# A gated graph layer on one core: the node stream cut into spans of 512 rows, three rounds of it behind the last quad, and zero rows from a wider source

**Trace summary.** The page is one execution under the profiler, slowest core; times in us unless marked ns, Lnnn a source line. Parts: engine busy times, 40 slices in busy tenths (PEclk is TensorE's granted clock), DMA queues, the critical chain, the costliest instruction groups (busy, mean ns, idle before and its releaser), DMA issues.

```text
span 1413.3 us, 19159 instructions
## 1 busy us (share of the span) xinstructions
PE 1218.8 (86%) x5619; PEld 831.8 (59%) x5619; DVE 1128.2 (80%) x3437; ACT 942.7 (67%) x1867; POOL 1048.0 (74%) x804
## 2 busy tenths in 40 slices
PE   7878888889888888888888888884599999999993
PEld 2224566666666666666666666663376767666672
DVE  8998999999999999999999999993145545454542
ACT  0005899998999999999998999994243434344340
POOL 8877777777677777777777677754188888888886
PEclk9988999999999999999999999997799999999997
DMA  9999899998999999999998999994578787777765
GB/s 307 363 367 350 267 302 303 307 307 251 301 301 301 304 309 305 300 302 311 302 298 253 304 298 301 301 294 80 165 126 144 130 144 131 144 140 134 143 102 56
DMA packets 168873, 348.04 MB, mean 246 GB/s; under 512 B 20960, under 2 KB 105920, under 8 KB 168768
## 3 DMA queue, kind: packets, MB, share of 16 engines
q1 hardware_dynamic: 96640, 268.78, 55.8%
q0 software_dynamic: 72128, 78.02, 33.3%
HBM read 163.21 MB, written 183.53 MB: 245 GB/s over the span
## 4 chain that ended last, share of the span: by engine, by line
DVE 44%; POOL 23%; issue 15%; DMA 13%; PE 2%; ACT 1%; SPq 0%; DVEq 0%; POOLq 0%; ACTq 0%
POOL out_rows L434 19%; DVE stats L802 11%; DVE hs L978 10%; DMA segment_sums<-row_now,add_idx 9%; DVE stats L809 3%; DVE high_hot L858 3%; DVE edge_a L988 3%; DVE equal L947 3%; DMA xs<-in_x 3%; DVE msg L970 3%; DVE low_hot L857 3%; POOL segment_sums L405 2%; DVE edge_a L983 1%; POOL look_now L395 1%; POOL xg L385 1%
## 5 line engine op out<-in xcount | busy, mean ns | idle before, releaser
L475 ACT ACTIVATE ps_u<-xs,shift,rstd 128x256 f32<-128x256 f32 x784 | 406.4, 564 | 76.8 <-PE ps_u L631 47.6
L405 POOL DMA_INDIRECT segment_sums<-row_now,add_idx x196 | 314.8, 1606 | 143.4 <-DMA segment_sums<-row_now,add_idx 83.1
L434 POOL DMA_INDIRECT out_rows<-xg,out_idx x196 | 317.2, 1618 | 91.0 <-issue 62.7
L802 DVE BATCH_NORM_STATS2 stats<-xs 128x6 f32<-128x256 f32 x784 | 268.7, 409 | 3.7 <-DMA xs<-in_x 3.7
L978 DVE TENSOR_TENSOR hs<-ps_u,xs 128x512 f32<-128x512 f32 x392 | 258.3, 679 | 12.8 <-PE ps_u L636 12.7
L385 POOL DMA_INDIRECT xg<-in_x,dst_i x196 | 216.1, 1103 | 59.6 <-issue 58.0
L395 POOL DMA_INDIRECT look_now<-slot_table,look_idx x196 | 194.1, 990 | 62.1 <-issue 55.5
L636 PE MATMUL ps_u<-lone_parts,all_ones 128*128 128x512 bf16 x392 | 143.4, 386 | 69.0 <-ACT ps_u L475 66.1
L1061 DVE TENSOR_SCALAR edge_a<-edge_a 128x1024 f32<-128x1024 f32 x49 | 35.6, 727 | 195.9 <-ACT edge_a L560 195.9
L664 PE MATMUL ps_f<-wf_s,edge_a 128*128 128x256 f32 x784 | 182.3, 386 | 0.0
L760 PE MATMUL ps_u<-wo_s,edge_b 128*128 128x256 f32 x784 | 179.1, 382 | 2.4 <-DVE xg L1078 2.4
(11 more groups left out here) (131 smaller groups left out, 1919.9 us busy)
## 6 DMA issues: line engine op xcount, KB each, us to landing
xs<-in_x SPq DMA_DIRECT2D x98, 1024.0 KB, 8.3
out_rows<-hs SPq DMA_DIRECT2D x98, 1024.0 KB, 5.3
segment_sums<-zeros SPq DMA_DIRECT2D x5, 5280.0 KB, 48.3
row_now<-segment_sums SPq DMA_DIRECT2D x49, 528.0 KB, 3.8
attr<-in_attr_t SPq DMA_DIRECT2D x49, 128.0 KB
xg<-in_x,dst_i POOLq DMA_INDIRECT x196, 5.7
look_now<-slot_table,look_idx POOLq DMA_INDIRECT x196
segment_sums<-row_now,add_idx POOLq DMA_INDIRECT x196
```

The lines of the kernel that those rows point to most:

```text
L405: pool.indirect_dma_start(sums[:, :], at(add_idx[:, q % RN, j:j + 1]), row_now[:, q % RN, j], None, compute_op=ALU.add).then_inc(added, 16)
L434: pool.indirect_dma_start(out[:, :], at(out_idx[:, q % 4, j:j + 1]), f_out_rows[:, q % 4, j], None, compute_op=ALU.add).then_inc(out_added ...
L475: ins = act.activation(ps_u[:, k, bass.ts(i, F)], xs[:, g % XS, a], ACT.Relu, bias=shift[:, q % 2, c:c + 1], scale=rstd[:, q % 2, c:c + 1])
L802: ins = dve.bn_stats(stats[:, q % 2, h * GA + a], xs[:, g % XS, a])
```

**Starting point.**

| | before |
|---|---|
| median of three runs | 1407.16 us (1406.83 to 1427.68) |
| profiled execution, its span | 1415.11 us, 1413.3 us |
| TensorE / VectorE / ScalarE / GpSimd busy | 86% / 80% / 67% / 74% |
| VectorE busy, 200 to 934 us | 720.79 of 734.00 us |
| GpSimd busy, 200 to 934 us | 547.11 of 734.00 us |
| granted TensorE clock in that stretch | 1.00 |
| DMA share and rate in that stretch | 0.99, 299 GB/s |
| chain of waits: VectorE, GpSimd, issue, DMA | 44%, 23%, 15%, 13% |
| zeroing of the sums, five stores, to landing | 48.3 us each |

**Computes.**

```python
h = jnp.maximum(_layernorm(x, axis=-1), 0.0)
# _L0_gnn_ref(h, rbf, dist_cut, idx_i=src, idx_j=dst, ...):
    h = x @ W_in2f
    Wij = ssp(rbf @ Wf1 + bf1) @ Wf2 + bf2      # ssp = softplus - log 2
    Wij = Wij * dist_cut
    x_ij = h[idx_j] * Wij
    m = jax.ops.segment_sum(x_ij, idx_i, num_segments=n_atoms)
    m = ssp(m @ Wo1 + bo1) @ Wo2 + bo2
    return x + m
x = x + _L0_gnn_ref(h, ...)
```

**Modification.** A group is 512 rows instead of 1024, one span with four rows a partition. Buffers hold the same number of rows (eight groups of `xs`, four of `hs`). Twelve light rounds have six banks instead of eight, and three late rounds of eight banks follow the last quad. Gathers are spread over 42 quads instead of 44. The zeroing reads four rows a piece from the last buffer of the ring of kept rows, and that buffer is used for rows only after the zero stores have landed. Two small sums of the statistics become one operation.

```diff
-GA = 8
-SPANS = 2
+GA = 4
-LATE = 2
-ROUNDS = QUADS + LATE // 2
-LIGHT = tuple(QUADS * (2 * i + 1) // (2 * LATE) for i in range(LATE))
+GB = GA // 2
+BANKS = GROUPS * GB
+FULL = 8
+LATE = 24
+ROUNDS = QUADS + LATE // FULL
+LIGHTS = LATE // GB
+LIGHT = tuple(2 + (QUADS - 2) * (2 * i + 1) // (2 * LIGHTS) for i in range(LIGHTS))
...
-XS, HS, XG, RN, EN = 4, 2, 21, 4, 2
-GATHER_QUADS = QUADS - 5
+XS, HS, XG, RN, EN = 8, 4, 21, 4, 2
+GATHER_QUADS = QUADS - 7
...
+        zero_rows = row_now[:, RN - 1].rearrange("p j f -> p (j f)")
...
-            return dram[base:base + GR, :].rearrange("(s p a) f -> p s (a f)", s=SPANS, p=P)
+            return dram[base:base + GR, :].rearrange("(p a) f -> p (a f)", p=P)
+        def banks_in(r):
+            return FULL - GB if r in LIGHT else FULL
+        def first_bank(r):
+            return FULL * r - GB * sum(1 for q in LIGHT if q < r)
...
-                sp.dma_start(sums[n * rows:(n + 1) * rows, :].rearrange("(p a) f -> p a f", a=ZERO_A),
-                             zeros[:, :].unsqueeze(1).broadcast_to([P, ZERO_A, ROW])).then_inc(sums_zeroed, 16)
+                sp.dma_start(sums[n * rows:(n + 1) * rows, :].rearrange("(p a j) f -> p a (j f)", a=ZERO_A // JT, j=JT),
+                             zero_rows[:, 0:JT * ROW].unsqueeze(1).broadcast_to([P, ZERO_A // JT, JT * ROW])).then_inc(sums_zeroed, 16)
...
             def keep_rows(q):
                 if q >= RN:
                     act.wait_ge(added, (q - RN + 1) * 64)
+                if q == RN - 1:
+                    act.wait_ge(sums_zeroed, 16 * ZERO_STEPS)
+                    act.wait_ge(trash_zeroed, 16)
...
-                dve.tensor_tensor(st_sum[:, :], me, mo, ALU.add)
-                dve.tensor_tensor(st_b[:, :], stats[:, q % 2, :, 2], stats[:, q % 2, :, 5], ALU.add
+                dve.tensor_tensor(st_two[:, :, :], stats[:, q % 2, :, 1:3], stats[:, q % 2, :, 4:6], ALU.add
                                   ).then_inc(small_step, 1)
...
             def combine(q, n):
-                g, a = first_group(q) + n // 4, 2 * (n % 4)
-                if n % 4 == 0 and g >= HS:
+                bank = first_bank(q) + n
+                g, a = bank // GB, 2 * (bank % GB)
+                if bank % GB == 0 and g >= HS:
                     dve.wait_ge(out_stored[g % HS], 16 * (g // HS))
-                dve.wait_ge(lone_added, 4 * g + n % 4 + 1)
+                dve.wait_ge(lone_added, bank + 1)
```

More of the change, by code:

```diff
@@ L19 @@
 OVERLAP = GROUPS * GR - ATOMS
-LATE = 2
-ROUNDS = QUADS + LATE // 2
-LIGHT = tuple(QUADS * (2 * i + 1) // (2 * LATE) for i in range(LATE))
+GB = GA // 2
[5 more added lines that the diff above has]
+LIGHT = tuple(2 + (QUADS - 2) * (2 * i + 1) // (2 * LIGHTS) for i in range(LIGHTS))
+assert len(set(LIGHT)) == LIGHTS and FULL * ROUNDS == BANKS + LATE
 LOW, HIGH = 256, 392
@@ L43 @@
 BAND = 32
-assert GROUPS == 2 * QUADS and LOW * HIGH > ATOMS and SUM_ROWS == P * ZERO_STEPS * ZERO_A and HC <= P
+assert GROUPS == 4 * QUADS and LOW * HIGH > ATOMS and SUM_ROWS == P * ZERO_STEPS * ZERO_A and HC <= P
 def build(nc, x, src_cols, dst_cols, attr_t, weight_cols, w_in, wf1, bf1, wf2, bf2, wo1, bo1, wo2, bo2, out):
@@ L139, in build @@
         all_ones = sb("all_ones", [P, P], bf16)
-        zeros = sb("zeros", [P, ROW])
         eps_col = sb("eps_col", [P, 1])
@@ L162, in build @@
         out_idx = sb("out_idx", [P, 4, JT], i32)
-        NS = 2 * GA + JT
+        NS = 2 * FULL + JT
         stats = sb("stats", [P, 2, NS, 6])
         st_a = sb("st_a", [P, NS])
-        st_b = sb("st_b", [P, NS])
         st_c = sb("st_c", [P, NS])
-        st_sum = sb("st_sum", [P, NS])
+        st_two = sb("st_two", [P, NS, 2])
         st_var = sb("st_var", [P, NS])
@@ L262, in group_rows @@
             base = g * GR - OVERLAP if g else 0
-            return dram[base:base + GR, :].rearrange("(s p a) f -> p s (a f)", s=SPANS, p=P)
[L265 to L272, removed]
+            return dram[base:base + GR, :].rearrange("(p a) f -> p (a f)", p=P)
[3 more added lines that the diff above has]
+            return FULL * r - GB * sum(1 for q in LIGHT if q < r)
         def has_bank(r, n):
-            return n < 4 * groups_in(r)
-        assert first_group(ROUNDS) == GROUPS
+            return n < banks_in(r)
         @block.sync
@@ L284, in load_x @@
             def load_x(g):
-                sp.dma_start(by_span(xs[:, g % XS]), group_rows(x, g)).then_inc(x_loaded[g % XS], 16)
+                sp.dma_start(flat(xs[:, g % XS]), group_rows(x, g)).then_inc(x_loaded[g % XS], 16)
             def load_attr(q):
@@ L299, in _ @@
             load(7, wo2_s[:, :, :], by_chunk(wo2))
-            load_x(0)
-            load_x(1)
+            for g in range(XS // 2):
+                load_x(g)
             load(8, bf1_c[:, :], bf1)
@@ L309, in _ @@
             load(6, wo1_s[:, :, :], by_chunk(wo1))
-            load_x(2)
-            load_x(3)
+            for g in range(XS // 2, XS):
+                load_x(g)
             sp.wait_ge(zero_made, 1)
@@ L314, in _ @@
                 rows = P * ZERO_A
-                sp.dma_start(sums[n * rows:(n + 1) * rows, :].rearrange("(p a) f -> p a f", a=ZERO_A),
-                             zeros[:, :].unsqueeze(1).broadcast_to([P, ZERO_A, ROW])).then_inc(sums_zeroed, 16)
-            spare_a = (OUT_ROWS - ATOMS) // 112
-            sp.dma_start(out[ATOMS:OUT_ROWS, :].rearrange("(p a) f -> p a f", a=spare_a),
-                         zeros[0:112, 0:F].unsqueeze(1).broadcast_to([112, spare_a, F])).then_inc(trash_zeroed, 16)
+                sp.dma_start(sums[n * rows:(n + 1) * rows, :].rearrange("(p a j) f -> p a (j f)", a=ZERO_A // JT, j=JT),
+                             zero_rows[:, 0:JT * ROW].unsqueeze(1).broadcast_to([P, ZERO_A // JT, JT * ROW])).then_inc(sums_zeroed, 16)
+            spare_a = (OUT_ROWS - ATOMS) // (56 * JT)
+            sp.dma_start(out[ATOMS:OUT_ROWS, :].rearrange("(p a j) f -> p a (j f)", a=spare_a, j=JT),
+                         zero_rows[0:56, 0:JT * F].unsqueeze(1).broadcast_to([56, spare_a, JT * F])
+                         ).then_inc(trash_zeroed, 16)
             sp.wait_ge(slots_made, 1)
@@ L331, in _ @@
             for r in range(ROUNDS):
-                for g in range(first_group(r), first_group(r + 1)):
+                ended = range(first_bank(r) // GB, first_bank(r + 1) // GB)
+                for g in ended:
                     if g == GROUPS - HS:
@@ L336, in _ @@
                             load_sums(q)
-                    sp.wait_ge(part_summed, 4 * (g + 1))
+                    sp.wait_ge(part_summed, GB * (g + 1))
                     if g == 1:
                         sp.wait_ge(out_stored[0], 16)
-                    sp.dma_start(group_rows(out, g), by_span(hs[:, g % HS])).then_inc(out_stored[g % HS], 16)
+                    sp.dma_start(group_rows(out, g), flat(hs[:, g % HS])).then_inc(out_stored[g % HS], 16)
                     if g + XS < GROUPS:
                         load_x(g + XS)
-                    if g == first_group(r) and r + 2 < QUADS:
+                    if g == ended[0] and r + 2 < QUADS:
                         sp.wait_ge(filt1_done, r + 1)
@@ L457, in norm_edges @@
                 for j in range(JT):
-                    c = 2 * GA + j
+                    c = 2 * FULL + j
                     ins = act.activation(h_rows[:, j], xg[:, q % XG, j], ACT.Relu,
@@ L463, in norm_stream @@
             def norm_stream(q, n):
-                g, k = first_group(q) + n // 4, n % KC
-                part = 4 * g + n % 4
+                bank = first_bank(q) + n
+                g, k = bank // GB, bank % KC
                 if n == 0:
                     act.wait_ge(norm_ready, q + 1)
-                if part < KC:
+                if bank < KC:
                     act.wait_ge(lone_opened, 1)
                 else:
-                    act.wait_ge(part_summed, part - KC + 1)
+                    act.wait_ge(part_summed, bank - KC + 1)
                 for i in range(2):
-                    a = 2 * (n % 4) + i
-                    c = (n // 4) * GA + a
+                    a, c = 2 * (bank % GB) + i, 2 * n + i
                     ins = act.activation(ps_u[:, k, bass.ts(i, F)], xs[:, g % XS, a], ACT.Relu,
@@ L529, in _ @@
                     first_exp(r)
-                if has_bank(r, 4):
-                    norm_stream(r, 4)
+                norm_stream(r, 4)
                 if r < QUADS:
                     copy_edges(r)
-                if has_bank(r, 5):
-                    norm_stream(r, 5)
+                norm_stream(r, 5)
                 if r < QUADS:
@@ L634, in add_lone @@
             def add_lone(q, n):
-                pe.wait_ge(stream_normed, 4 * first_group(q) + n + 1)
-                pe.matmul(ps_u[:, n % KC], all_ones[:, :], flat(lone_parts[:, :, :]), start=False, stop=True,
+                bank = first_bank(q) + n
+                pe.wait_ge(stream_normed, bank + 1)
```

(65 more changed lines are left out.)

**After the run.** Run time went up by 2.6%.

The changed kernel takes 1452.66 us as the median of four runs (1444.29 to 1469.71) against 1408.28 us before. The ratio is 1.0263, with an interval of 1.0144 to 1.0381: the kernel is slower, and whether by more than 2% is not settled. Runs more than 1.5% above the fastest of their kernel count in the medians of this text, but not in its ratios. The forecast was 1400 us.

The account below looks back on a forecast made before the run. GpSimd's adds into the segment sums were taken as the bound, not VectorE. Gains of 3 us (first add), 2 (gathers) and 5 (landings), less 3 for late traffic, made 7 us: 1400 us forecast, within 1382 to 1410.

Parts of the forecast that it names:

- The adds of GpSimd, not VectorE, set when the last stage starts: Adds into the segment sums, 17.5 us a quad, set the sums' load at 998.88; if they follow VectorE, gain near 28 us.
- nothing makes the adds shorter: GpSimd's adds: four adds, four lookups and a quad's gathers remain, and the landing wait, 4.94 us with the stream running.
- their landings get slightly shorter under a lighter stream: Adds into the segment sums: slightly shorter landings under a lighter stream, 5 us gained.
- a longer landing stood in it only beside the last 14 pairs: End of the adds: late traffic beside the last adds, 3 us lost.
- The gain on VectorE: Quad rounds: 16 fewer banks save about 22 us, one small operation a round 7 us; rounds end near 928, not 960.
- Rows kept earlier only lengthen the queue: Rows that VectorE keeps earlier for GpSimd's adds only lengthen the adds' queue; no size given.
- not at 970: Stream's end: two added late rounds give back 13 us each, so it ends near 970, off the path.
- The first add came 1.2 us earlier, not 3: Start of the adds: zeroing in longer pieces brings an earlier first add, 3 us gained.
- The danger that the prediction named, late traffic beside the last 14 pairs: Strongest way to a slower time: denser late stream keeps the last 14 pairs about 1 us more than now, giving 1420 us.
- the gathers that end two quads earlier: GpSimd's gathers, ending two quads earlier: 2 us gained.

**Why the prediction was wrong.**

**The main cause.** The change makes the adds into the segment sums wait longer for their own landing, because its twelve light rounds (six banks of the stream instead of eight), spread over the loop, keep moving the stream's transfers of 512 rows against the adds. The adds and the stream share the 16 DMA engines: after the change the queue of GpSimd's DMAs took 33.2% of their time and the queue that carries the stream 53.8%. The wait for landings went from 83.1 to 136.8 us, 42 quads of adds from 734.2 to 771.5 us, and the load of the sums from 998.88 to 1036.20 us. With the same twelve light rounds taken one after another at the start, and nothing else changed, the adds fell back only while those lasted and kept an even distance for the 33 quads behind them; the wait was 88.4 us, the 42 quads took 725.1 us, and the kernel 1418.4 us as the median of ten runs, which wins back 34 of the 44 us lost. With half of the stream's stores left out, the adds kept their distance through the spread light rounds too, and the kernel took 1399.9 us in one run. So it is stream traffic that lengthens the landing, and the placement of the light rounds that brings most of the loss about.

How the placement does it is read from the start of the adds less the start of their message (the lag), and argued more than shown. Before, adds and stream both repeated every 17.1 us for up to twenty rounds, the adds at a distance from the bursts of 1 MB at which a landing took 4.6 to 6.3 us; at each of the two light rounds the adds met the bursts, landings took 7.6 to 9.2 us, and the lag grew by 8 to 9 us, half a round, before it held again. Twelve light rounds gave it no time to hold, and it grew to 67 us.

**What held.** The adds of GpSimd, not VectorE, set when the last stage starts, and nothing behind the load of the sums changed: 414.4 us before, 414.5 after. The end of the adds came later by 37.3 us and the span by 37.4.

**The step that failed.** The forecast said that nothing makes the adds shorter except that their landings get slightly shorter under a lighter stream, for 5 us of gain; a longer landing stood in it only beside the last 14 pairs, for 3 us. It priced a landing by how many bytes the stream moves in all. The bytes did get fewer (286 GB/s against 298 from 200 to 900 us), and the waits for landings grew by 53.7 us, all idle time before the adds by 40.6. With the light rounds at the start the same stretch carried 294 GB/s, and the waits were 48.4 us shorter than with them spread. So the total of bytes does not set the wait; when the bytes move relative to the adds counts more. The timeline before had it to be read: the adds were slowest, 19 to 21 us a quad, in two quads at each of the only two light rounds, and the change makes twelve of them.

**The gain on VectorE was mis-sized.** Taking 16 banks out of the quad rounds and one small operation out of each was to save 22 and 7 us. A normal round went from 17.1 to 17.0 us, and the one interval between messages that shows two banks less took 16.2, not 14.4. Statistics of those banks fall into the interval before it, and there VectorE waits 1.0 to 1.1 us for TensorE, so that it still took 16.9 us. With half of the stores left out, where VectorE never waited for the adds, the 48 intervals between the first and the last message took 805.7 us against 819.3 before: 13.6 us saved, half of the 29.

**"Rows kept earlier only lengthen the queue" was half of it.** The queue did lengthen, but it has an end: a kept row waits until the adds of the row four quads earlier have landed. At a lag of 67 us that wait stops VectorE, 17.1 us in all, and ScalarE, 16.0 us, and the rounds become as slow as the adds. The stream ended at 1008.9 us, not at 970.

**Smaller terms.** The first add came 1.2 us earlier, not 3, though the last zero store landed at 111.6 us instead of 127.3: only a wait of 2.7 us for the slot table was left to save, as GpSimd's gathers and look-ups otherwise run back to back up to that add. The danger that the prediction named, late traffic beside the last 14 pairs, cost next to nothing here: from the start of quad 42 to the load of the sums it took 106.3 us against 105.1. Where the kernel before was given only the three late rounds and the light rounds that go with them, it took 111.3. What the gathers that end two quads earlier gave is in no run by itself.

**What stays open.** The transfers of 512 rows seem to have a share of their own. With only one late round and four light rounds the adds held their distance from quad 6 to 24 and then fell back by 25 us up to quad 42, where the quads took 749.4 us; the kernel took from 1414.59 to 1449.09 us. With six spread light rounds and transfers of 1 MB the lag stepped at three of the six, yet the quads took 733.7 us, as before, in a run of 1421.56 us; two others took 1439.79 and 1453.7 us, without a profile. So the loss in the quads needs the light rounds and, as far as these runs go, the smaller transfers with them. Whether their size or their moments count is not settled: issuing two at a time took 1466.6 us, but it also shifted the pairs in each light round and let VectorE wait 25.7 us for loads. That each step is about half a round is read from the lags; why some light rounds cause none is not known, nor why five of the ten runs with the light rounds at the start took 1423 us or more. The Trainium skill, page "DMA: Bandwidth & Descriptors", section "Rules for kernel authors", recommends at least 1 MiB a transfer for bandwidth. The rows here agree in kind, a load of 512 KB landing in 5.9 us and one of 1 MB in 8.3, but no run here shows that this is what the adds lost.

**What to carry to other kernels.**

When two chains of work share the DMA engines and run at the same period, their distance is part of the tuning: plot one number a round, here the start of the adds less the start of the message, and look for steps before the period of either is changed. Here, irregular rounds taken together at the start cost less than the same rounds spread evenly (1418.4 against 1452.7 us); that is worth a trial elsewhere. A wait for the landing of one's own transfers should be priced by where its neighbours' bursts lie, and not by their total bytes alone.

**What the runs showed of the hardware.**

The zero stores went in pieces of four rows (4224 bytes) instead of one. The windows show, from 60 to 110 us, 416 GB/s instead of 366 at a DMA share of 1.02 instead of 1.07, and the store of the slot table right behind them landed in 2.7 us instead of 13.3. A single zero store took no less time to land (50.7 us in the median against 48.3, several being in flight at once), but the last one landed 15.7 us earlier. The window of the kernel after (stretch, us, busy time of TensorE, weight loads, VectorE, ScalarE, GpSimd, granted clock, DMA share, GB/s):

```profile
60.00:110.00 50.00, 33.49 (x153) 10.98 (x152) 48.07 (x200) 0.73 (x3) 39.63 (x35) 0.86 1.02 416
```

That the adds and the stream keep one distance for twenty or thirty rounds was not expected either: the lag stayed between 35.7 and 37.0 us for 33 quads in the run with the light rounds first. There the profile puts no wait of an add down to its rows, and the stream waits for the adds only when the ring is full.
